# A two-layer graph network: 20 looked-up source columns in every chunk of both layers, none of them fetched beforehand

## The diff under test

Layer 0 loses its two fetched columns: it now looks up five quads of four columns, as layer 1 does, and gathers 42 columns. The 104 fetches and the buffer that lay in the type array are gone, so that array is padded at the start and loaded without a wait. A chunk's edge features come in one DMA of 128 partitions instead of three of 112, 15 and 1. The split of the node rows into three bf16 parts walks in the order in which the parts are stored. Four pieces of VectorE's preparation move from behind the loop that makes the table's tiles into it, and the eight loads of the relation stack are all issued by SyncE.

```diff
-    def __init__(self, n, known, edge_types, kinds, strips, mats, rows):
-        self.n, self.known, self.edge_types, self.kinds = n, known, edge_types, kinds
+    def __init__(self, n, edge_types, kinds, strips, mats, rows):
+        self.n, self.edge_types, self.kinds = n, edge_types, kinds
         self.quads = QUADS[n]
         self.strips, self.mats, self.rows = strips, mats, rows
-        self.widths = [DUO] * known + [QUAD] * (self.quads - known)
-        self.share = sum(self.widths)
+        self.share = self.quads * QUAD
         self.own = CHUNK - self.share
-        self.starts = [sum(self.widths[:q]) for q in range(self.quads)]
         self.duos = self.share // DUO
-        self.looked_up = (self.quads - self.known) * QUAD
 
     def columns_before(self, k):
 
-        return min(self.looked_up, -(-k * self.looked_up // self.own) + LEAD)
+        return min(self.share, -(-k * self.share // self.own) + LEAD)
...
-    KNOWN = (1, 0)
-    SHARE = max(quads * QUAD - known * (QUAD - DUO) for quads, known in zip(QUADS, KNOWN))
+    SHARE = max(QUADS) * QUAD
...
-
-        known = t8_sb[:, 0:CHUNKS * DUO * D].bitcast(F32).rearrange("p (c f) -> p c f", f=D)
...
         he_body, he_last = edge_views(edge_attr)
+        he_full = bass.AP(tensor=edge_attr.tensor, offset=edge_attr.offset,
+                          ap=[[COLS * D, P], [D, FULL * CHUNK], [1, D]])
...
                 sp.dma_start(rel_w[:, :, 0:D], relation_dram.rearrange("(r i) o -> i r o", i=D)).then_inc(rel_in, 16)
                 sp.dma_start(rel_rows[:, :, :], relation_dram.rearrange("(r i) o -> r i o", i=D)).then_inc(rel_in, 16)
                 sp.wait_ge(rel_parts_set, 1)
-                for k in range(0, len(RIGHT_PARTS), 2):
+                for k in range(len(RIGHT_PARTS)):
                     sp.dma_start(rel_stack[k * D:(k + 1) * D, :], rel_parts[:, RIGHT_PARTS[k], :]).then_inc(stack_in, 16)
...
-            def load_he(n, h):
-                sp.dma_start(he[0:REST, h, :, :], he_body[0:REST, col(n), :]).then_inc(he_in[h], 16)
-                sp.dma_start(he[REST:P - 1, h, :, :], he_body[REST:P - 1, col(n), :]).then_inc(he_in[h], 16)
-
             def pair(i):
                 for h in range(2):
                     wait_past(sp, he_used[h], i)
-                    load_he(i * 2 + h, h)
-                    sp.dma_start(he[P - 1:P, h, :, :], he_last[:, col(i * 2 + h), :]).then_inc(he_in[h], 16)
+                    sp.dma_start(he[:, h, :, :], he_full[:, col(i * 2 + h), :]).then_inc(he_in[h], 16)
...
-
-            pool.wait_ge(edges_in, EDGES_IN)
-            pool.sem_inc(gather_begun, 1)
-            for n in range(CHUNKS):
-                for k in range(DUO):
-                    at = n * CHUNK + layers[0].own + k
-                    pool.indirect_dma_start(out=known[:, n * DUO + k, :], out_offset=None, in_=x,
-                                            in_offset=bass.IndirectOffsetOnAxis(ap=src_sb[:, at:at + 1], axis=0)
-                                            ).then_inc(known_in, 16)
...
-                        at = lay.starts[q] + c
+                for k in range(2):
+                    for c in range(QUAD):
+                        at = q * QUAD + c
...
-                if q >= lay.known:
-
-                    before = (m, q - 1) if q > lay.known else (m - 1, lay.quads - 1)
-                    wait_past(pe, products_used[lay.n], lay.done(*before, duo))
-                    b = lay.half(parity, q)
-                    for t, edges in columns:
-                        for g in range(BLOCKS):
-                            for part in range(3):
-                                last = pe.matmul(ps_table[duo][:, t, 0:BLOCK_W], hot_key[:, b, g, edges],
-                                                 node_parts[:, part, g, :, :].rearrange("p f j -> p (f j)"),
-                                                 start=(g == 0 and part == 0), stop=(g == BLOCKS - 1 and part == 2))
-                        last.then_inc(looked_up[lay.n], 1)
-                    hot = hot_type[0:lay.strips, b, :]
-                else:
-                    hot = hot_known[:, :]
-                before = (m, q - 1) if q > 0 and duo * DUO < lay.widths[q - 1] else (m - 1, lay.quads - 1)
+                before = (m, q - 1) if q > 0 else (m - 1, lay.quads - 1)
                 wait_past(pe, products_used[lay.n], lay.done(*before, duo))
+                b = lay.half(parity, q)
+                for t, edges in columns:
+                    for g in range(BLOCKS):
+                        for part in range(3):
+                            last = pe.matmul(ps_table[duo][:, t, 0:BLOCK_W], hot_key[:, b, g, edges],
+                                             node_parts[:, part, g, :, :].rearrange("p f j -> p (f j)"),
+                                             start=(g == 0 and part == 0), stop=(g == BLOCKS - 1 and part == 2))
+                    last.then_inc(looked_up[lay.n], 1)
                 for t, edges in columns:
                     for k, mats_part in enumerate(lay.mats):
-                        last = pe.matmul(ps_table[duo][:, DUO, t * D * D:(t + 1) * D * D], hot[:, edges],
+                        last = pe.matmul(ps_table[duo][:, DUO, t * D * D:(t + 1) * D * D],
+                                         hot_type[0:lay.strips, b, edges],
                                          mats_part, start=(k == 0), stop=(k == len(lay.mats) - 1))
                 last.then_inc(products_ps[lay.n], 1)
...
-            act.wait_ge(rel_parts_set, 1)
-            for k in range(1, len(RIGHT_PARTS), 2):
-                act.dma_start(rel_stack[k * D:(k + 1) * D, :], rel_parts[:, RIGHT_PARTS[k], :]).then_inc(stack_in, 16)
...
-            for a in (src_sb, t90_sb):
+            for a in (src_sb, t90_sb, t8_sb):
                 pad_edges(a)
...
             def split_nodes(nodes):
-                return split(nodes.rearrange("p (j g) f -> p j g f", g=BLOCKS),
-                             whole[:, 0:PADDED * D].rearrange("p (j g f) -> p j g f", g=BLOCKS, f=D),
-                             [node_parts[:, k, :, :, :].rearrange("p g f j -> p j g f") for k in range(3)])
+                return split(nodes.rearrange("p (j g) f -> p g f j", g=BLOCKS),
+                             whole[:, 0:PADDED * D].rearrange("p (g f j) -> p g f j", g=BLOCKS, f=D),
+                             [node_parts[:, k, :, :, :] for k in range(3)])
...
 
+            def relation_parts():
+                dve.wait_ge(rel_parts_set, 1)
+                split(rel_rows[:, :, :].rearrange("r i o -> r o i"),
+                      whole[0:RELS, 0:D * D].rearrange("r (o i) -> r o i", i=D),
+                      [rel_mats[:, k, :, :] for k in range(3)]).then_inc(product_mats_set[0], 1)
+                dve.wait_ge(product_mats_set[0], 1)
+
+            def target_scores():
+                by_target = whole[:, 0:TILES * D].rearrange("p (t f) -> p t f", f=D)
+                step(dve.tensor_tensor(by_target, x_sb[:, 0:TILES, :],
+                                       dst_w[:, :].unsqueeze(1).to_broadcast([P, TILES, D]), ALU.mult))
+                step(dve.tensor_reduce(dst_score[:, :], by_target, AX, ALU.add))
+
+            def target_order():
+                step(dve.tensor_tensor(whole[:, 0:COLS - 1], dst_sb[:, 2:1 + COLS], dst_sb[:, 1:COLS], ALU.is_ge))
+                step(dve.tensor_reduce(ordered[:, 1:2], whole[:, 0:COLS - 1], AX, ALU.add))
+                dve.tensor_scalar(ordered[:, 2:3], ordered[:, 1:2], float(COLS - 1), None, ALU.is_equal)
+                step(dve.tensor_tensor(ordered[:, 3:4], dst_sb[:, 1:2], dst_before[:, :], ALU.is_ge))
+                dve.tensor_tensor(ordered[:, 0:1], ordered[:, 2:3], ordered[:, 3:4], ALU.mult).then_inc(order_set, 1)
+
+            def first_targets():
+                step(dve.tensor_copy(first[:, 0:1], dst_sb[:, 1:2]))
+                step(dve.tensor_scalar(whole[:, :], dst_sb[:, 1:1 + COLS], first[:, 0:1], None, ALU.is_equal))
+                step(dve.tensor_reduce(first[:, 1:2], whole[:, :], AX, ALU.add))
+                dve.tensor_tensor(fix_row[:, :], run_start[:, :], first[:, 1:2], ALU.add)
+                dve.tensor_scalar(first[:, 2:3], first[:, 1:2], float(COLS), None, ALU.is_equal)
+
+            def tiles_from(lo, hi):
+                with dve.Fori(lo, hi) as j:
+                    for of_four in range(2):
+                        pair(j * 2 + (of_four - 1), j, of_four)
+
             hold(0)
             pair(0, 0, 1)
-            with dve.Fori(1, BLOCK_TILES - 1) as j:
-                for of_four in range(2):
-                    pair(j * 2 + (of_four - 1), j, of_four)
+            tiles_from(1, 5)
+            relation_parts()
+            tiles_from(5, 9)
+            target_scores()
+            tiles_from(9, 13)
+            target_order()
+            tiles_from(13, 17)
+            first_targets()
+            tiles_from(17, BLOCK_TILES - 1)
             pair(PICKS - 2, BLOCK_TILES - 1, 0)
```

(144 more changed lines are left out.)

3 lines of the change are left out of this document (removed).

## What the kernel has to compute

```python
# layer 0
h_src = h[src]
e = concat([h_src @ Ws.T, he @ Ws.T, h[dst] @ Ws.T], axis=1) @ Wa.T
msg = einsum('ei,eio->eo', h_src, W_rel[rel_type]) * e        # W_rel = w_comp x basis, 90 matrices of 16 x 16
x = layernorm(x + segment_sum(msg, dst))
# layer 1
msg = einsum('emh,eh->em', edge_emb[edge_type], x[src])       # 8 matrices of 16 x 16
m = segment_sum(msg, dst)
x = layernorm(x + gru(m, x))
```

## The kernel as it stood

| | before |
|---|---|
| median of 3 runs | 6264.22 us (6259.8 to 6265.45) |
| the profiled execution | 6261.77 us |
| its span | 6260.0 us |
| TensorE matmul busy | 4971.3 us (79%) |
| GpSimd busy | 4624.7 us (74%) |
| VectorE busy | 4499.9 us (72%) |
| ScalarE busy | 2919.7 us (47%) |
| chain that ended last | PE 51%, DVE 16%, POOL 15%, issue 9%, DMA 7% |

### One profiled run, no edit

The page is one execution under the profiler, slowest core; times in us unless marked ns, Lnnn a source line. Parts: engine busy times, 40 slices in busy tenths (PEclk is TensorE's granted clock), DMA queues, the critical chain, the costliest instruction groups (busy, mean ns, idle before and its releaser), DMA issues.

```text
span 6260.0 us, 95180 instructions
## 1 busy us (share of the span) xinstructions
PE 4971.3 (79%) x31357; PEld 3009.1 (48%) x31357; DVE 4499.9 (72%) x8569; ACT 2919.7 (47%) x3761; POOL 4624.7 (74%) x4885
## 2 busy tenths in 40 slices
PE   4667777877777877777747898989898899999874
PEld 1244444444444544444434555555555555555543
DVE  6677777777777777777746777777777777777764
ACT  5633444444444444444414555555555555555543
POOL 5776777777777777777765777777777777777776
PEclk8688889888888988888857999999999999999995
DMA  9711111111111111111121222222222222222221
GB/s 305 271 27 30 36 36 36 36 33 30 36 36 36 36 33 31 35 36 36 33 54 28 17 16 16 16 16 16 16 16 16 16 16 16 16 16 16 16 17 14
DMA packets 649000, 244.67 MB, mean 39 GB/s; under 512 B 531744, under 2 KB 622323, under 8 KB 648304
## 3 DMA queue, kind: packets, MB, share of 16 engines
q0 software_dynamic: 156128, 44.51, 8.8%
q10 hardware_dynamic: 421870, 84.39, 7.9%
q1 hardware_dynamic: 70946, 115.06, 5.4%
HBM read 78.24 MB, written 164.99 MB: 39 GB/s over the span
## 4 chain that ended last, share of the span: by engine, by line
PE 51%; DVE 16%; POOL 15%; issue 9%; DMA 7%; ACT 1%; POOLq 0%; DVEq 0%; ACTq 0%; SPq 0%
PE ps_table L713 44%; POOL rows L533 13%; DVE scanned L1182 4%; PE ps_table L724 4%; DVE source L1223 3%; DVE picked L1218 3%; DVE by_in L1226 2%; DMA relation_table<-scanned 2%; PE ps_misc L692 2%; POOL sums L533 2%; DMA rows<-type_table,idx 2%; DMA rows<-relation_table,idx 2%; DVE he_dot L1286 1%; ACT scanned L870 1%; DMA sums<-scanned,group_row 1%
## 5 line engine op out<-in xcount | busy, mean ns | idle before, releaser
L713 PE MATMUL ps_table<-node_parts,hot_key 128*128 128x400 bf16 x22464 | 4174.7, 345 | 873.3 <-DVE by_in L1226 850.5
L713 PEld LDWEIGHTS ps_table<-node_parts,hot_key 128*128 128x128 bf16 x22464 | 2233.9, 101 | 2533.2 <-DVE by_in L1226 819.7
L533 POOL DMA_INDIRECT rows<-relation_table,idx x2288 | 2168.3, 948 | 712.0 <-issue 641.4
L533 POOL DMA_INDIRECT rows<-type_table,idx x2184 | 2068.5, 947 | 708.0 <-issue 609.0
L898 ACT ACTIVATE hot_key<-ps_misc,less_key 128x512 bf16<-128x512 f16 x1872 | 1134.1, 688 | 2985.7 <-PE ps_misc L692 2985.7
L1218 DVE TENSOR_TENSOR picked<-ps_table,hot_tile 128x800 f32<-128x800 f32 x936 | 919.4, 982 | 538.5 <-PE ps_table L724 537.1
L1223 DVE TENSOR_REDUCE source<-picked 128x32 f32<-128x800 f32 x936 | 922.9, 986 | 32.0
L903 ACT ACTIVATE hot_key<-hot_key,ones 128x2048 bf16<-128x2048 bf16 x468 | 937.0, 2002 | 15.3
L1231 DVE TENSOR_REDUCE rows<-by_in 128x32 f32<-128x512 f32 x988 | 678.6, 687 | 33.6
L1226 DVE TENSOR_TENSOR by_in<-ps_table,source 128x512 f32<-128x512 f32 x936 | 647.0, 691 | 32.6
L1066 DVE SCALAR_TENSOR_TENSOR idx<-src_sb,t_sb 128x44 int32 (+3 forms) x108 | 22.8, 212 | 818.6 <-DMA rows<-relation_table,idx 493.2
(11 more groups left out here) (209 smaller groups left out, 1900.9 us busy)
## 6 DMA issues: line engine op xcount, KB each, us to landing
scanned<-scanned ACTq DMA_DIRECT2D x52, 992.0 KB
relation_table<-scanned SPq DMA_DIRECT2D x50, 765.0 KB
relation_table<-t_buf SPq DMA_DIRECT2D x48, 765.0 KB, 6.7
rows<-relation_table,idx POOLq DMA_INDIRECT x2288
rows<-type_table,idx POOLq DMA_INDIRECT x2184
scanned<-scanned ACTq DMA_DIRECT2D x52, 496.0 KB
he<-in_edge_attr SPq DMA_DIRECT2D x52, 434.0 KB
type_table<-t_buf SPq DMA_DIRECT2D x14, 448.0 KB, 3.0
```

The lines of the kernel that those rows point to most:

```text
L533: pool.indirect_dma_start(out=rows[:, k, :], out_offset=None, in_=table, in_offset=bass.IndirectOffsetOnAxis(ap=index[:, k:k + 1], axis=0) ...
L713: last = pe.matmul(ps_table[duo][:, t, 0:BLOCK_W], hot_key[:, b, g, edges], node_parts[:, part, g, :, :].rearrange("p f j -> p (f j)"), st ...
```

## On the chip

Change in run time: -2.7%.

| | before | after |
|---|---|---|
| median | 6263.49 us (6259.8 to 6265.45, 8 runs) | 6090.81 us (6085.41 to 6094.35, 8 runs) |
| ratio | | 0.9725 (95% interval 0.9714 to 0.9735) |
| the profiled execution | 6261.77 us | 6088.41 us |
| its span | 6260.0 us | 6086.6 us |

The kernel became 2.75% faster, 172.7 us by the medians and 173.4 us by the two spans. Five marks, the first on GpSimd's timeline and the others on the chain, cut both spans into six stages; the differences add up to the whole. A gather's transfer is marked at the start of its DMA piece, which lasts another 2.3 to 2.4 us.

What follows compares the result with a forecast made beforehand. The prediction took GpSimd's gather to set the pace of both layers. From 6264 us it took 105 (layer 0), 16 (between the layers) and 12 (start): about 6130 us, between 6085 and 6205.

Steps and rivals of the forecast that it cites:

- That the three engines nearly meet and cost a little: Layer 0: with TensorE near 49 to 50 us and VectorE about 47, a chunk takes about 52.9 us, gaining some 105 us.
- That TensorE's clock would recover: Layer 0: TensorE's work, 52.6 us a chunk at the clocks seen, falls nearer 49 to 50 us with fewer idle stretches.
- That the fetches are off the path: Start of the kernel: the fetches were held to be off the path, so no gain was counted for them.
- The split of the node rows: Strided passes of 7.4 us become about 2 us each: about 16 us between layers, mostly hidden at the start.
- The single load of edge rows: Edge loads: the single edge load was held to be off the path, with no gain counted.
- The way to the other side: Layer 0: TensorE and VectorE wait on each other's two PSUM buffers, 56 us a chunk, about 6290 us; slower: 0.05.

## Review

### Why the prediction was right, and which of its steps were not

The prediction was 6130 us, between 6085 and 6205; 6090.81 us was measured. The side and the main mechanism were right, and the gain was larger than forecast, 173 us for 133.

The main cause of the gain is that every chunk of layer 0 makes 42 gathers instead of 44. GpSimd issues one each 1.248 us and sets the pace; two fewer in 52 chunks are 130 us, and layer 0 became 128.8 us shorter. The kernel before with two gathers of each chunk left out, their columns set to zero and nothing else changed, took 6134.84 us instead of 6260.89, with the same 52.43 us a chunk. The kernel after with two more left out took 5967.94 us, 49.9 us a chunk, which is 40 times 1.248: the gather still set the pace there.

*That the three engines nearly meet and cost a little.* This term was mis-sized. The prediction took 2.5 us off a chunk and gave back half a microsecond for TensorE, VectorE and the gather running close together: 52.9 us a chunk, 105 us in all. Measured were 52.43 us and 129 us. The costs of the engines had been read well: TensorE was forecast at 49 to 50 us a chunk and is busy 50.2 (479/500 of 52.43), VectorE was forecast at 47 and is busy 46.7. But engines at 50.2 and 46.7 us under a limit of 52.43 took nothing from it. TensorE's remaining 2.2 us of idle time a chunk (62.9 us in 28.6 chunks) were enough, and the gather kept its spacing.

*That TensorE's clock would recover.* Right, from 0.88 to 0.99 in layer 0. It was not itself a gain: the kernel before with 42 gathers had the same chunk time at 0.90. By the prediction's sum it made the room for four more looked-up columns: at the clocks seen before, TensorE's work comes to 52.6 us a chunk, just over the limit of 52.43. No run held the clock down to show it.

*That the fetches are off the path.* This was the step that failed in its mechanism. The 104 fetches lie in a stage that the table's stores seem to bound, and their results are used much later. But GpSimd's timeline shows its indirect DMAs one behind the other, 1.25 us apart, as the program lists them: behind the fetches came 98 run fetches (one for each tile of nodes), and only then the gather. With the 104 fetches put back alone the kernel took 6109.69 us instead of 6090.81, and its first gather started at 304.76 us instead of 278.38. The start gained 23.2 us where 12 were forecast. The 12 were put down to the split and to VectorE's moved pieces; with the pieces moved back alone the first gather started at 288.05 us, so they explain 9.7 us. With the fetches in place they gain nothing at the start, so that the forecast gain came at all was owed to a part of the change that the forecast had put at nothing.

*The split of the node rows.* About 16 us were forecast between the layers, and it is 17.9: three passes of VectorE of 7.4 us each became 1.52, 1.00 and 1.84. At the start the split also became 18 us shorter, 25.1 to 7.3, but as forecast nearly nothing came of it. VectorE's timeline of the kernel after, the last pass before and the first instruction after the wait for the edges:

```profile
25.39 1.74 DVE L976 TENSOR_TENSOR t_buf<-whole,t_buf 16x1530 bf16<-16x1530 f32 x1
44.72 0.31 DVE L1024 SCALAR_TENSOR_TENSOR idx<-src_sb,t_sb 128x42 int32<-128x42 int32 x2 [17.59 <-DMA dst_after<-in_dst]
```

VectorE arrives early and stands 17.59 us until the edges have landed; the same instruction began at 44.83 us before.

*The single load of edge rows.* It was called off the path, and no wait of VectorE for it stands among the waits of either trace in layer 0. Neither it nor the relation stack's loads were timed by themselves. The remaining 3.8 us between the layers, which the prediction did not have, are mostly the DMA that adds the carries (sums that go over from one partition to the next), 6.51 us before and 3.36 after. It took 6.48 us in the kernel before with two gathers left out, where layer 1's types are loaded just ahead of it, and 3.2 to 3.8 in the other three runs, where they are loaded some 100 us earlier; that the types' load got in its way is likely, but only argued.

*The way to the other side* (TensorE and VectorE waiting on each other's two buffers, 56 us a chunk, 6290 us) did not come. TensorE's wait for VectorE's buffers fell from 319.4 to 62.9 us in 1500. Even with 40 gathers the two kept up: that kernel took 5967.94 us, TensorE busy 99% at full clock.

### What to carry to other kernels

When one engine's issue rate sets the pace of a loop, count its issues and multiply: work moved from it to engines with idle time pays in full until one of them fills the interval, and their busy shares (and TensorE's granted clock, which here went from 0.88 to 0.99 as its wait for buffers fell from 319.4 to 62.9 us) say how much room there is. Work that an engine does early is not free because its result is needed late; ask what stands behind it on that engine. The chain that ended last named TensorE for 63% of the kernel after, and yet two gathers fewer a chunk took 123 us off: where two engines run within a few per cent of each other, an experiment that takes a little from one tells which of them leads.

### What the runs showed of the hardware that was not expected

An indirect DMA of 128 rows costs GpSimd 0.94 us and 0.30 us of issue whatever the row holds: the node rows of 16 floats, the table rows of 17 and the run fetches of 62 integers all follow each other at 1.25 us.

The price of VectorE's stride lies here in the write. Casting 1600 floats to bf16 takes 7.35 us where the 2-byte output jumps by 25 elements, 1.52 us where instead the float input is strided (by 64 elements), and 1.00 us where both are contiguous. Reading the same 2-byte elements at the same jump of 25 costs far less: the whole subtraction that did so took 2.96 us, hardly more than the 2.90 of the same subtraction with these elements contiguous and the floats strided. Whether a strided write of 4-byte elements costs as much, no run shows. The Trainium skill, in "Advanced Engine Details and Errata", section "SBUF Cachelines", says that a pattern which meets a new 16-byte line with each access is slowed and that the tolerance depends on the data type; the trace agrees that such a pattern is slowed, and shows the strided write adding 6.35 us and the strided read 0.52 us to the cast, a difference that the section does not make. That the tolerance depends on the data type no run here shows: the two casts differ in the side that is strided and in the jump as well as in the type.
